# Pairs between the attention's blocks: fixed counts written out, in place of loops with loaded limits

## The edit

The stretches no longer have loops. In each block a fixed number of pairs is written out, 9 in layer 0 and 4 and then 5 in layer 1, so 45 in either layer; the words of a stretch's pairs are all loaded at its head. The pairs from the 46th on, 28 of 73, run in one loop behind the last block. The row of limits and its loads go. The bodies of a pair stay as they were.

```diff
...
 LAG = 1
-PARTS = 7
-KPARTS = 3
+BLOCK0 = (0, 1, 3, 4, 5, 6, 8, 9)
+BLOCKK = (0, 1, 3, 4)
+BLOCK1 = (0, 1, 3, 4, 5)
+FIXED = 45
 MAXN = NG * NT + 2
...
                 do(v.tensor_copy(bi_row[:], ps[0:1, 7 * B + D + 4:7 * B + D + 4 + NG]))
-                ch.link(v.memset(seg_row[:, 0:1], 0))
-
-                parts = NC * PARTS
-                ch.link(v.tensor_copy(seg_row[:, 1:parts], bi_row[:, 0:parts - 1]))
-                ch.link(v.tensor_copy(seg_row[:, parts:parts + 1], bi_row[:, NG - 1:NG]))
                 ch.link(v.memset(w_row[:, 0:1], NT))
...
-            reached = [None]
-
-            def segment(L, at, n0, k0, k1):
-
-                s0 = v.value_load(seg_row[0:1, bass.ds(at, 1)], min_val=0, max_val=MAXN) if k0 == 0 else reached[0]
-                s1 = v.value_load(seg_row[0:1, bass.ds(at + k1, 1)], min_val=1, max_val=MAXN)
-                reached[0] = s1
-                with v.Fori(s0, s1) as n:
...
+            def pair(L, n, n0, word):
+
+                g4 = v.snap(word // (1 << 12) % 128 * GT, min_val=0, max_val=(NG - 1) * GT)
+                w128 = v.snap(word % 4096, min_val=0, max_val=NT * P)
+                wp = v.snap(word // (1 << 19) * AP_, min_val=0, max_val=NT * AP_)
+                for h in range(2):
+                    v.wait_ge(S["half_used"], (n + n0) * 2 + (h + 1))
+                    for j in range(GH * h, GH * (h + 1)):
+                        i = v.tensor_scalar(oh[:, j, :], iota[:, bass.ds(w128, P)], dst[:, bass.ds(g4 + j, 1)], None, ALU.is_equal)
+                    i.then_inc(S["oh_half"], 1)
+                v.wait_ge(S["added"], n + n0 + (1 + L))
+                r = acc[:, bass.ds(wp, AP_)]
+                v.tensor_tensor(r, r, ps[:, bass.ds(((n + n0 + 1) % 2) * B + 6 * B, AP_)], ALU.add).then_inc(S["added"], 1)
+
+            def pair_word(n):
+                return v.value_load(pair_row[0:1, bass.ds(n, 1)], min_val=0, max_val=((NT + 1) << 19) - 1)
+
+            def pairs(L, base, n0, parts, k0, k1):
+
+                words = [pair_word(base + k) for k in range(parts[k0], parts[k1])]
+                for k, word in zip(range(parts[k0], parts[k1]), words):
+                    pair(L, base + k, n0, word)
+
+            def other_pairs(L, n0):
+                end = v.value_load(bi_row[0:1, NG - 1:NG], min_val=NG, max_val=MAXN)
+                with v.Fori(FIXED, end) as n:
+                    pair(L, n, n0, pair_word(n))
 
...
                         ch.loop(c, 2)
-                        segment(L, c * KPARTS, n0, 0, 1)
+                        pairs(L, c * BLOCKK[-1], n0, BLOCKK, 0, 1)
                         features(c, False)
-                        segment(L, c * KPARTS, n0, 1, 2)
-                        segment(L, c * KPARTS, n0, 2, 3)
+                        pairs(L, c * BLOCKK[-1], n0, BLOCKK, 1, 2)
+                        pairs(L, c * BLOCKK[-1], n0, BLOCKK, 2, 3)
                         keys_values(c)
...
                     heads()
-                at0 = (0, NC * KPARTS)[L]
-                parts = (PARTS, PARTS - KPARTS)[L]
+                blocks, at0 = ((BLOCK0, 0), (BLOCK1, NC * BLOCKK[-1]))[L]
                 with v.Fori(0, NC) as c:
-                    segment(L, c * parts + at0, n0, 0, 1)
+                    pairs(L, c * blocks[-1] + at0, n0, blocks, 0, 1)
                     held("b_exp_done", v5(L, c))
...
                         do(v.tensor_tensor(rows(c), rows(c), ps[:, 3 * B:3 * B + CT * D].rearrange("p (j f) -> p j f", f=D), ALU.add))
-                        segment(L, c * parts + at0, n0, 1, 2)
+                        pairs(L, c * blocks[-1] + at0, n0, blocks, 1, 2)
                         held("b_attn_in_psum", c + 1)
...
                             i.then_inc(S[z], 1)
-                            segment(L, c * parts + at0, n0, k, k + 1)
+                            pairs(L, c * blocks[-1] + at0, n0, blocks, k, k + 1)
                             held(w, c + 1)
...
                             if nb is tmp:
-                                segment(L, c * parts + at0, n0, k + 1, k + 2)
+                                pairs(L, c * blocks[-1] + at0, n0, blocks, k + 1, k + 2)
                             held(n, c + 1)
...
                         do(i)
-                        segment(L, c * parts + at0, n0, 2, 3)
+                        pairs(L, c * blocks[-1] + at0, n0, blocks, 2, 3)
                         held("b_y_in_psum", c + (NC + 1))
                         v.tensor_tensor(rows(c), rows(c), ps[:, 3 * B:3 * B + CT * D].rearrange("p (j f) -> p j f", f=D), ALU.add).then_inc(S["b_y_read"], 1)
-                        segment(L, c * parts + at0, n0, 3, 4)
+                        pairs(L, c * blocks[-1] + at0, n0, blocks, 3, 4)
                 ch.end(NC)
+                other_pairs(L, n0)
 
...
-            reached = [None]
-
-            def segment(L, at, n0, k0, k1):
-
-                s0 = pe.value_load(seg_row[0:1, bass.ds(at, 1)], min_val=0, max_val=MAXN) if k0 == 0 else reached[0]
-                s1 = pe.value_load(seg_row[0:1, bass.ds(at + k1, 1)], min_val=1, max_val=MAXN)
-                reached[0] = s1
-                with pe.Fori(s0, s1) as n:
...
+            def pair(L, n, n0, word):
+
+                g = pe.snap(word // (1 << 12) % 128, min_val=0, max_val=NG - 1)
+                pe.wait_ge(S["landed"], g + (NG * L + 1))
+                pe.sem_inc(S["idle_t"], 1)
+                for h in range(2):
+                    pe.wait_ge(S["oh_half"], (n + n0) * 2 + (h + 1))
+                    for j in range(GH * h, GH * (h + 1)):
+                        i = mm(ps[:, bass.ds(((n + n0) % 2) * B + 6 * B, AP_)], oh[:, j, :],
+                               ring[:, bass.ds((g % R) * (GT * AP_) + j * AP_, AP_)], start=j == 0, stop=j == GT - 1)
+                    i.then_inc(S["half_used"], 1)
+
+            def pair_word(n):
+                return pe.value_load(pair_row[0:1, bass.ds(n, 1)], min_val=0, max_val=((NT + 1) << 19) - 1)
+
+            def pairs(L, base, n0, parts, k0, k1):
+
+                words = [pair_word(base + k) for k in range(parts[k0], parts[k1])]
+                for k, word in zip(range(parts[k0], parts[k1]), words):
+                    pair(L, base + k, n0, word)
+
+            def other_pairs(L, n0):
+                end = pe.value_load(bi_row[0:1, NG - 1:NG], min_val=NG, max_val=MAXN)
+                with pe.Fori(FIXED, end) as n:
+                    pair(L, n, n0, pair_word(n))
 
...
                     with pe.Fori(0, NC - 1) as c:
-                        segment(L, c * KPARTS, n0, 0, 1)
-                        segment(L, c * KPARTS, n0, 1, 2)
+                        pairs(L, c * BLOCKK[-1], n0, BLOCKK, 0, 1)
+                        pairs(L, c * BLOCKK[-1], n0, BLOCKK, 1, 2)
                         outer_product(c)
                         rows_turned(c + 1)
-                        segment(L, c * KPARTS, n0, 2, 3)
+                        pairs(L, c * BLOCKK[-1], n0, BLOCKK, 2, 3)
                         products(c + 1)
-                    segment(L, (NC - 1) * KPARTS, n0, 0, 1)
-                    segment(L, (NC - 1) * KPARTS, n0, 1, 2)
+                    pairs(L, (NC - 1) * BLOCKK[-1], n0, BLOCKK, 0, 1)
+                    pairs(L, (NC - 1) * BLOCKK[-1], n0, BLOCKK, 1, 2)
                     outer_product(NC - 1)
-                    segment(L, (NC - 1) * KPARTS, n0, 2, 3)
+                    pairs(L, (NC - 1) * BLOCKK[-1], n0, BLOCKK, 2, 3)
                 pe.wait_ge(S["a_ktv_added"], NC * (L + 1) + 1)
...
                     pe.wait_ge(S["mproj_written"], 1)
-                at0 = (0, NC * KPARTS)[L]
-                parts = (PARTS, PARTS - KPARTS)[L]
+                blocks, at0 = ((BLOCK0, 0), (BLOCK1, NC * BLOCKK[-1]))[L]
                 with pe.Fori(0, NC) as c:
...
                         i.then_inc(S["b_attn_in_psum"], 1)
-                        segment(L, c * parts + at0, n0, 1, 4)
+                        pairs(L, c * blocks[-1] + at0, n0, blocks, 1, 4)
                         held("b_normed1", c + 1)
...
                         across(lambda k, m: wm1[:, k, m * P:(m + 1) * P], lambda k: QT[:, k * CN:(k + 1) * CN], both).then_inc(S["b_hidden_in_psum"], 1)
-                        segment(L, c * parts + at0, n0, 4, 5)
+                        pairs(L, c * blocks[-1] + at0, n0, blocks, 4, 5)
                         held("b_gelu_done", c + 1)
...
                     else:
-                        segment(L, c * parts + at0, n0, 0, 1)
+                        pairs(L, c * blocks[-1] + at0, n0, blocks, 0, 1)
                         held("b_q_written", v5(L, c))
                         across(lambda k, m: KS[:, m, :], lambda m: QT[:, m * CN:(m + 1) * CN], lambda m: (m,)).then_inc(S["b_den_in_psum"], 1)
-                        segment(L, c * parts + at0, n0, 1, 2)
+                        pairs(L, c * blocks[-1] + at0, n0, blocks, 1, 2)
                         held("b_q_scaled", c + 2)
...
```

(7 more changed lines are left out.)

## The computation

```python
# layer 0
h_sparse = _maxk(feat @ W_neigh, 32)
summed = jax.ops.segment_sum(h_sparse[src], dst, num_segments=n)
deg = jax.ops.segment_sum(jnp.ones((src.shape[0],)), dst, num_segments=n)
neigh = summed / jnp.maximum(deg, 1.0)[:, None]
# layer 1
msg = x[row] * norm[:, None]
agg = jax.ops.segment_sum(msg, col, num_segments=N)
return agg @ W.T + b
# attention, in both layers (q, k are elu + 1)
kv = jnp.einsum('nshd,nshm->nhmd', k, v)
z = 1.0 / (jnp.einsum('nlhd,nhd->nlh', q, ksum) + EPS)
t = jnp.einsum('nlhd,nhmd,nlh->nlhm', q, kv, z)
```

## Where the time went without the edit

| | before |
|---|---|
| time, median of 3 runs | 1741.72 us (1736.31 to 1741.77) |
| the profiled execution: its own time | 1739.52 us |
| its span | 1737.8 us |
| granted TensorE clock, mean | 0.865 of full speed |
| TensorE busy | 1327.1 us (76%) |
| VectorE busy | 873.9 us (50%) |
| GpSimd busy | 914.0 us (53%) |
| ScalarE busy | 388.3 us (22%) |
| the pairs' matmuls, both layers | 576.7 us, x2336 |
| the indirect gathers, layer 0 and layer 1 | 376.6 us and 377.2 us, x392 each |

### Its profile

One profiled execution on the slowest core, in us unless ns is written; L12 is line 12 of the kernel. 1 busy time (PEld: TensorE's weight loads), 2 busy tenths in 40 slices (PEclk: granted clock), 3 DMA queues, 4 the chain that ended last, 5 costly groups with the idle time before them and its releaser, 6 DMA issues.

```text
span 1737.8 us, 24537 instructions
## 1 busy us (share of the span) xinstructions
PE 1327.1 (76%) x5630; PEld 1030.1 (59%) x5631; DVE 873.9 (50%) x2988; ACT 388.3 (22%) x634; POOL 914.0 (53%) x954
## 2 busy tenths in 40 slices
PE   4778788887879957068278887777799881599996
PEld 3656666676767747057245655655577681366674
DVE  7974555555655566348532336665665442031314
ACT  3522223121220013057132110000000140233321
POOL 3127777777777710526677777777767103101111
PEclk8988989999999985579579898888899985799998
DMA  8614343343343310189364443444333104333410
GB/s 306 244 57 118 105 118 107 116 118 105 103 125 114 105 31 1 67 247 326 115 207 119 120 134 119 120 118 118 100 93 103 31 1 169 111 116 98 132 67 23
DMA packets 102917, 205.29 MB, mean 118 GB/s; under 512 B 20931, under 2 KB 64380, under 8 KB 101833
## 3 DMA queue, kind: packets, MB, share of 16 engines
q0 software_dynamic: 46048, 118.34, 23.1%
q1 hardware_dynamic: 56808, 86.27, 14.7%
HBM read 164.28 MB, written 50.09 MB: 123 GB/s over the span
## 4 chain that ended last, share of the span: by engine, by line
PE 36%; DVE 6%; issue 3%; ACT 2%; DMA 1%; POOL 1%; SPq 1%; DVEq 1%; POOLq 0%; ACTq 0%
PE ps L1508 13%; PE ps L1703 6%; PE ps L1692 6%; DVE TE L1145 2%; PE ps L1490 2%; PE ps L1397 2%; PE ps L1605 2%; PE ps L1619 1%; POOL slots L548 1%; PE ps L1391 1%; SPq L394 1%; DMA acc<-both 1%; PE ps L1518 1%; DVE X L1187 1%; PE ps L1639 1%
## 5 line engine op out<-in xcount | busy, mean ns | idle before, releaser
L1508 PE MATMUL ps<-ring,oh 128*128 x2336 | 576.7, 403 | 84.9 <-DVE oh L975 80.0
L1508 PEld LDWEIGHTS ps<-ring,oh 128*128 128x128 f32 x2336 | 460.3, 201 | 196.1 <-issue 126.2
L526 POOL DMA_INDIRECT ring<-both,src x392 | 376.6, 961 | 127.5 <-issue 118.8
L526 POOL DMA_INDIRECT ring<-table,src x392 | 377.2, 962 | 118.4 <-issue 116.1
L975 DVE TENSOR_SCALAR oh<-iota,dst 128x128 f32 x1168 | 261.0, 312 | 333.8 <-PE ps L1508 244.4
L548 POOL DMA_INDIRECT slots<-X,sidx x50 | 50.2, 1003 | 202.4 <-DVEq L1285 98.5
L567 POOL DMA_INDIRECT out_dram<-Wk,oidx x32 | 31.4, 982 | 209.6 <-DVEq L1345 188.2
L1703 PE MATMUL ps<-ring,acc 128*128 128x256 f32 (+1 forms) x512 | 112.6, 381 | 0.8 <-ACT acc L828 0.8
L1692 PE MATMUL ps<-xT,ring 128*128 128x489 f32 x256 | 108.6, 583 | 1.1 <-issue 1.1
L1703 PEld LDWEIGHTS ps<-ring,acc 128*128 128x128 f32 (+1 forms) x512 | 94.2, 185 | 17.5 <-ACT acc L828 1.5
L1327 DVE TENSOR_TENSOR Wk<-ps,lng 128x768 f32<-128x768 f32 x7 | 6.7, 957 | 192.4 <-PE ps L1703 192.4
(11 more groups left out here) (323 smaller groups left out, 1741.9 us busy)
## 6 DMA issues: line engine op xcount, KB each, us to landing
ring<-w_dram SPq DMA_DIRECT2D x16, 1024.0 KB, 7.0
slots<-acc SPq DMA_DIRECT2D x4, 1820.0 KB, 7.9
xT<-xnT_d SPq DMA_DIRECT2D x10, 640.0 KB
ring<-table,src POOLq DMA_INDIRECT x392, 2.8
ring<-both,src POOLq DMA_INDIRECT x392, 2.8
ring<-ew_dram SPq DMA_DIRECT2D x32, 192.5 KB, 3.8
ring<-slots SPq DMA_DIRECT2D x10, 520.0 KB, 6.3
acc<-ew_dram SPq DMA_DIRECT2D x24, 192.5 KB, 5.9
```

The costliest lines, as they stand in the source:

```text
L526: gp.indirect_dma_start(ring4[:, g % R, j, 0:D], None, table[L], bass.IndirectOffsetOnAxis(ap=src[:, t:t + 1], axis=0)).then_inc(slot_in[g ...
L1508: i = mm(ps[:, bass.ds(((n + n0) % 2) * B + 6 * B, AP_)], oh[:, j, :], ring[:, bass.ds((g % R) * (GT * AP_) + j * AP_, AP_)], start=j == 0 ...
```

## A guess before measuring

The prediction took GpSimd's gathers to set layer 0's end and to limit layer 1's gain to 7.5 us. Gains of 1 us in layer 0 and 5 in layer 1 gave 1741.7 - 6 = 1735.7, so 1736 us, range 1730 to 1748.

## Timing with the edit

The edit hardly moved the run time (+0.35%).

| | before | after |
|---|---|---|
| time, median of 20 runs each | 1740.72 us (1736.31 to 1744.08) | 1746.16 us (1738.70 to 1751.01) |
| ratio to before, 95% interval | | 1.0035 [1.0026, 1.0043] |
| the profiled execution: its own time | 1739.52 us | 1741.69 us |
| a second profiled execution | | 1747.01 us |

The change makes the kernel slower by 0.35%, about 6 us. The first profile after is a quick run of it (1741.69), so a second one, of the same kernel, is read beside it.

The account below looks back on a forecast made before the run.

Parts of the forecast that it names:

- way to a slower time that the prediction names: Layer 1: three pairs moved forward delay key blocks 3.5 us each, query blocks return nothing: 1752 us; chance of slower 0.22.
- The loads of limits that go were hidden where TensorE sets the pace.: Pair loops on TensorE: dropping the loads of limits was given no gain, citing 26 pairs run without a gap.
- Layer 0: at most 1.4 us can come back, for the gathers set the end.: Layer 0's end: last gather plus two pairs gives 629.7 against 631.1; at most 1.4 us back, 1 us counted.
- Layer 1: an estimate of 5 us.: Layer 1: at most 7.5 us back; moving about three pairs ahead of the keys' end was estimated to gain 5 us.

## Review

### Why the prediction was wrong

The forecast was 1736 us, 6 us faster than before; the change is 6 us slower. That the measured 1746.16 us still lies within the stated 1730 to 1748 us is luck: the one way to a slower time that the prediction names lies in layer 1, and the loss came in layer 0.

**The main cause: the changed kernel loads the words of a stretch's pairs together at its head, and TensorE's queue hides only part of that.** With this alone undone on TensorE, the kernel took 1728.35 us, 0.9937 of before, where the change as made took 1746.16, 1.0035 of before. In layer 0 each of the five blocks has a stretch of four pairs behind the attention's products. TensorE's timeline of the change there, in the third block (start us, length us, idle ahead), its waits in layer 0 (us in total, times, longest), its loads of a word in both layers, and those of this one stretch (min/median/max ns, first and last start):

```profile
318.39 0.28 PE L1591 MATMUL ps<-KVb,Kb 128*128 128x4 f32 x2
320.39 9.07 PE L1504 MATMUL ps<-ring,oh 128*128 x32 [1.71 <-issue]
```

```profile
PE ps L1504 <- issue: 9.1, 12, 1.8
```

```profile
L1509 PEldq TENSOR_LOAD <-pair_row x146: 296/303/498, 158.6 to 1365.2; - x146
...
L1509 PEldq TENSOR_LOAD <-pair_row x4: 296/298/307, 316.7 to 319.0; - x4
```

A load takes some 0.3 us, and with the register work between them the four loads start 0.77 us apart. The first starts 2.0 us before the attention's products end at 318.67, the last ends at 319.3, and the first pair's matmuls start at 320.39. So of the 3.7 us from the first load to the first matmul 2.0 us run beside products still in flight, and 1.7 us TensorE stands. Four such heads make 7.0 of the 9.1 us; that of the fifth block, as long, is put down in the profile to GpSimd's word that a group has landed. A single load is hidden whole: with the words one by one, in the fourth block, it starts at 387.3 us and the pair follows the products without a gap at 389.06. The kernel before had 2.0 us of such waits in layer 0, in eight pieces of 0.3 at most:

```profile
PE ps L1508 <- issue: 2.0, 8, 0.3
```

The second half of the cost comes behind the wait: two pairs take 9.07 us there, and 7.33 with the words one by one. Windows with the granted clock (third number from the end) of the change behind that wait, in the third, the fourth, the fifth and then the second block, and of the kernel with the words one by one at the same places of the third and the fourth:

```profile
320.00:330.00 10.00, 9.07 (x32) 7.11 (x32) 4.50 (x13) 0.00 (x0) 7.56 (x9) 0.83 0.36 103
395.00:405.00 10.00, 9.04 (x32) 7.12 (x32) 4.38 (x13) 0.00 (x0) 7.56 (x9) 0.83 0.36 105
470.00:480.00 10.00, 9.07 (x32) 7.07 (x32) 4.38 (x13) 0.00 (x0) 7.56 (x9) 0.83 0.36 105
247.00:255.00 8.00, 7.35 (x32) 5.90 (x32) 4.43 (x13) 0.00 (x0) 6.07 (x7) 1.00 0.35 99
```

```profile
317.00:325.00 8.00, 7.72 (x37) 6.27 (x36) 4.97 (x17) 0.00 (x0) 6.17 (x7) 1.00 0.39 111
389.00:397.00 8.00, 7.48 (x35) 5.94 (x33) 5.06 (x16) 0.00 (x0) 6.17 (x7) 1.00 0.38 107
```

So part of the stretch ran at the lower level, 1.2 GHz, in three blocks, after TensorE had stood 1.7 us; in the second block, after 1.73 us, it stayed at 1.00. The Trainium skill's page "TensorE: Matmul & The Clock Gate" (Part 1) says that the gate gives the array half its pulses when TensorE has been idle; the trace agrees in the three blocks, with 0.83 against 1.00, and shows no such fall in the second. Wait and clock together cost 3.4 us in the fourth block, from its first pair to that of the fifth, as TensorE's timelines of the change and of the kernel with the words one by one show:

```profile
385.72 3.64 PE L1504 MATMUL ps<-ring,oh 128*128 x16
460.78 3.64 PE L1504 MATMUL ps<-ring,oh 128*128 x16
```

```profile
381.20 3.64 PE L1504 MATMUL ps<-ring,oh 128*128 x16
452.88 3.64 PE L1504 MATMUL ps<-ring,oh 128*128 x16
```

The block takes 75.06 us for 71.68. The third costs 3.4 us too, the first 3.0, and the second, where the clock stayed up, 1.6: there it is the wait alone. Up to the 47th pair, counted from TensorE's first matmul of layer 0's blocks (the first query product), layer 0 takes 390.8 and 393.2 us in the two profiles of the change and 376.0 with the words one by one: 15 to 17 us. With VectorE's loop over the other pairs at its old place in both, it takes 382.9 us with the words at the head and 365.8 with the words one by one: 17 us.

**"The loads of limits that go were hidden where TensorE sets the pace."** This is the step that failed. It looked at the loads that go, and not at where the new ones stand, for which the sum has no term: a loop loads the word of one pair at a time, and the written-out stretch loads four in a row, which cost 15 to 17 us. Nor were the old loops free. The gapless run that the prediction cites is one loop of 26 pairs, inside which no limit is loaded, so it could not show that. With words one by one and the loop at its old place, the 47th pair ends 365.8 us behind the first query product, against 374.8 before, where TensorE's timeline ends it at 533.77:

```profile
523.74 10.03 PE L1508 MATMUL ps<-ring,oh 128*128 x32 [3.76 <-DVE oh L975]
```

The change gave some 9 us in layer 0's blocks and took 15 to 17. Of the 9 us, 4.5 are shorter waits for one-hots (50.9 us for 55.4 up to there) and 2.0 the waits of "issue", which are gone; the rest is not taken apart here.

**Layer 0: at most 1.4 us can come back, for the gathers set the end.** Wrong on both sides: the change lost time there, and with the words one by one the layer's last addition came at 633.9 us for 639.8, 5.9 us sooner, though its last pair ended 2.2 us later. The last pair is not the end of the layer. Before, VectorE ran the last block's second normalization and additions behind its last one-hots:

```profile
628.60 0.18 DVE L1118 RECIPROCAL rt<-rt 128x5 f32<-128x5 f32 x1
...
635.75 1.77 DVE L1138 TENSOR_TENSOR X<-X,Vb 128x256 f32 x5
639.80 0.42 DVE L1166 TENSOR_TENSOR acc<-acc,ps  x1 [2.28 <-issue]
```

The pairs ended at 631.1 and the rest of the kernel went on at 639.8. The change's loop behind the block puts that work ahead of the loop:

```profile
522.99 0.18 DVE L1120 RECIPROCAL rt<-rt 128x5 f32<-128x5 f32 x1
...
530.14 1.77 DVE L1140 TENSOR_TENSOR X<-X,Vb 128x256 f32 x5
534.15 1.66 DVE L964 TENSOR_SCALAR oh<-iota,dst 128x128 f32 x8 [2.23 <-issue]
...
644.73 0.42 DVE L1169 TENSOR_TENSOR acc<-acc,ps  x1 [2.96 <-PE ps L1504]
```

The prediction has no term for this move. It makes TensorE wait 7.9 us ahead of the loop and takes 8 us from behind it. What that is worth depends on what sets the pace of the last pairs. Where it is TensorE, the wait and the slow pairs behind it cost more than comes back: the old kernel with the loop moved behind took 1.0042 of before, and the change with VectorE's loop moved back took 1.0012 for 1.0035. Where it is the gathers, the wait falls into time in which TensorE would have stood for them (12.3 us with words one by one and the loop at its old place), and the 8 us at the end are a gain: 1728.35 us with the loop behind against 1736.51 with it at the old place. So in the changed kernel the place of the loop is a cost only because the loads at the head had made TensorE the pace. In the kernel before, TensorE set the pace of the last pairs too, 97.13 us without a gap, and there the move costs as well.

**Layer 1: an estimate of 5 us.** The sign was right and the size too large: from the first gather to the last addition the change took 514.1 and 512.8 us against 516.1. There the stretches have one or two pairs, and the last pairs wait for the gathers (3.87 us for the last landing). With the change in layer 1 alone the time was 0.9998 [0.9988, 1.0009] of before.

**The way to a slower time that the prediction names: three pairs put ahead of the keys' end hold up the keys' blocks, by 3.5 us each, and the query blocks give nothing back.** The first half happened. The first product behind the keys' blocks, before and after:

```profile
1040.85 1.51 PE L1560 MATMUL ps<-wm,Vb 128*128 128x256 f32 x4 [0.47 <-ACT Vb L704]
```

```profile
1050.62 1.13 PE L1570 MATMUL ps<-wm,Vb 128*128 128x256 f32 x4 [0.48 <-ACT Vb L705]
```

Counted from layer 1's first gather it starts at 184.85 us before and at 191.52 after, 6.7 us more for the three pairs. But the query blocks gave back more than that, and layer 1 became shorter. The kernel got slower by another way.

The spread of the changed kernel (1738.70 to 1751.01 us against 1736.31 to 1744.08) fits a layer 0 that ends by TensorE's pairs, so that each later start and each fall of the clock reaches the end; two profiles are too few to show it.

### What to carry to other kernels

When a loop is written out, see where each register load goes: a load just ahead of its use ran beside the matmuls in flight, four in a row at a stretch's head left TensorE standing 1.7 us each time, and in three blocks of five the clock fell behind it. Before a bound is read off the last item of a stream, look for what other engines still have to do behind it: here some 8 us of VectorE's work stood between the last pair and the next stage. And a move of work from behind a stream to ahead of it has to be costed at the pace-setter of that stream; the same move cost 0.23% (1.0012 to 1.0035 of before) and gave 0.45% (0.9982 to 0.9937) in kernels that differed in nothing but where TensorE loaded its words.

### What the runs showed of the hardware

- A load of one word into TensorE's registers took 303 ns (296 to 498), and four in a row started 0.77 us apart. The first started 2.0 us before the matmuls issued ahead of it had ended, which hid one load but not four.
- Two waits of nearly one length, 1.73 and 1.71 us, were followed by a granted clock of 1.00 in one block and 0.83 in the next, so that the wait alone does not decide it.
- In the changed kernel layer 0's loop ran at (613.56 - 544.75) / 18 = 3.82 us a pair, with 0.27 us of idle at every second pair, and in the one with VectorE's loop back in the stretch at 100.88 / 27 = 3.74 without a gap. VectorE stood 1.29 to 1.31 us ahead of the first one-hots of a pair in the first and some 1.06 before. The body is the same; why is open. It is worth 2 us in 26 pairs.
